# Redistributing the row-maximum units of an attention stage over pipeline slots, and moving a weight split within a slot

## The diff under test

Slots 0 to 3 hold 12, 20, 12 and 4 row units instead of 12, 16, 14 and 6. Slot 1 takes eight units of batch 2 (steps 13 to 20) instead of four; slot 2 takes its last four (steps 3 to 6) and then eight of batch 3 (steps 15 to 22); slot 3 the last four of batch 3 (steps 3 to 6). What follows the maxima moves with them: in slot 2 the split of batch 2's maxima goes from step 11 to step 7. The pieces of W2 move within slot 2: ScalarE's casts from steps 1, 3, 5, 7 to 7, 9, 11, 13, and GpSimd's subtractions from steps 2 to 9 to steps 8 to 15.

```diff
-ROW_STEPS = (range(12), [*range(12), *range(13, 17)], [*range(3, 11), *range(17, 23)], range(3, 9))
+ROW_STEPS = (range(12), [*range(12), *range(13, 21)], [*range(3, 7), *range(15, 23)], range(3, 7))
 LAG = 7
...
                         where(diagonal, [[0, TB], [1, P]], 0, -1, ALU.is_ge, 0.0).then_inc(prob_done, 1)
-                    if s == 2 and 2 <= i < 2 + M1:
-                        W2_rest(i - 2)
+                    if s == 2 and 8 <= i < 8 + M1:
+                        W2_rest(i - 8)
...
                     if 2 <= s <= B + 1 and block_step(s, i) == 1:
                         ln_apply(x3, 3, s - 2).then_inc(w_done, 1)
-                    if s == 2 and i in (1, 3, 5, 7):
-                        second_weights(i // 2)
+                    if s == 2 and i in (7, 9, 11, 13):
+                        second_weights((i - 7) // 2)
```

## What the kernel has to compute

```python
x = x + tanh(g_xattn[0]) * fp8_matmul(layernorm(x), ctx)
x = x + tanh(g_ffn[0])   * experts(layernorm(x), ...)          # top 2 of 8 experts, then w3
x = x + tanh(g_xattn[1]) * causal_attention(layernorm(x), ctx, ctx)   # 16 heads of 16
x = x + tanh(g_ffn[1])   * block_ffn(layernorm(x), Wr, br, W1, W2)

# causal_attention: softmax over the keys, with the row maximum subtracted
scores = einsum('bhqd,bhkd->bhqk', q, k) * 16 ** -0.5 ; masked above the diagonal
exp_c  = exp(scores - scores.max(-1))
out    = (exp_c / exp_c.sum(-1)) @ v
# block_ffn: 4 of 16 blocks of 64 hidden features are kept for each token
mask = top4(softmax(x @ Wr.T + br))
h = gelu(x @ W1.T) * mask      # 1024 hidden features
y = h @ W2.T
```

## Baseline

| | |
|---|---|
| time, median of 3 runs | 216.13 us (213.45 to 217.89) |
| the profiled execution: time, span | 214.55 us, 212.8 us |
| mean granted TensorE clock | 0.973 of full speed |
| busy: TensorE, VectorE, ScalarE, GpSimd | 79%, 68%, 57%, 47% |
| chain that ended last, by engine | PE 45%, DVE 28%, ACT 9%, issue 7%, POOL 5% |
| slots as the trace shows them | slot 0 about 69 to 84 us, slot 1 to 104, slot 2 to 136, slot 3 to 162 |

### Profiler output for the unedited kernel

How to read it: one execution, slowest core, us unless ns; L and a number is a source line. 1 busy time by engine, 2 the same in 40 slices (tenths; PEclk the granted TensorE clock), 3 DMA queues, 4 the chain that set the end, 5 groups by cost and what they waited for, 6 DMA issues and landing times.

```text
span 212.8 us, 4751 instructions
## 1 busy us (share of the span) xinstructions
PE 168.2 (79%) x1764; PEld 128.9 (61%) x1765; DVE 143.8 (68%) x405; ACT 121.0 (57%) x210; POOL 99.1 (47%) x176
## 2 busy tenths in 40 slices
PE   0049557877999778896778789699996999978994
PEld 0037345554676355654546349588795787968993
DVE  4988999776498887872769686578475343855312
ACT  2599954765965986875983603663636545320220
POOL 7861013102649365467489405753257533650451
PEclk9999987999999999999999599999999999999998
DMA  6787999323000000500000000000100000000001
GB/s 180 215 288 226 121 106 112 42 60 145 3 0 2 5 0 3 202 0 8 0 0 3 5 3 0 2 2 3 32 25 0 3 25 25 3 0 25 31 0 49
DMA packets 6207, 10.39 MB, mean 49 GB/s; under 512 B 1670, under 2 KB 5158, under 8 KB 5801
## 3 DMA queue, kind: packets, MB, share of 16 engines
q1 hardware_dynamic: 5033, 9.04, 18.7%
q10 hardware_dynamic: 1088, 1.05, 1.6%
q0 software_dynamic: 64, 0.00, 0.1%
HBM read 6.75 MB, written 1.05 MB: 37 GB/s over the span
## 4 chain that ended last, share of the span: by engine, by line
PE 45%; DVE 28%; ACT 9%; issue 7%; POOL 5%; DMA 3%; SPq 1%; POOLq 0%; DVEq 0%; ACTq 0%
PE PS L1406 7%; PE PS L1399 5%; PE PS L1338 5%; DVE negm L937 4%; PE PS L1237 4%; PE PS L1324 3%; PE PS L1300 3%; DVE bn L738 2%; PE PS L1303 2%; PE PS L1264 2%; DMA x<-in_x 2%; DVE g_h L1029 2%; ACT xn L532 2%; DVE xb L967 2%; PE PS L1372 2%
## 5 line engine op out<-in xcount | busy, mean ns | idle before, releaser
L694 ACT ACTIVATE prob<-PS 128x384 f32<-128x384 f32 x64 | 28.1, 492 | 20.1 <-PE PS L1325 19.7
L515 POOL TENSOR_TENSOR g_l<-cx,g_h 128x256 fp32r<-128x256 f32 x32 | 23.6, 745 | 33.7 <-DVE g_h L1029 33.7
L937 DVE TENSOR_REDUCE negm<-PS 128x2 f32<-128x512 f32 (+1 forms) x48 | 31.9, 687 | 10.3 <-PE PS L1303 9.4
L397 POOL TENSOR_SCALAR_AFFINE_SELECT prob<-prob 128x256 f32<-128x256 f32 x64 | 25.3, 410 | 24.1 <-ACT prob L694 24.1
L711 ACT ACTIVATE cx<-PS 128x256 f32<-128x256 f32 x32 | 12.3, 385 | 38.1 <-PE PS L1399 27.1
L425 POOL TENSOR_TENSOR rstd<-vare,half_neg 128x2 f32<-128x2 f32 x16 | 11.2, 699 | 23.4 <-DVE vare L734 23.3
L1406 PE MATMUL PS<-W_h,g_h 128*128 128x256 f32 x64 | 19.9, 311 | 2.6 <-ACT cx L711 2.4
L1029 DVE CAST g_h<-cx 128x256 fp32r<-128x256 f32 x32 | 11.0, 350 | 14.7 <-ACT cx L711 14.4
L1300 PE MATMUL PS<-caus_b,ident_b 128*128 128x256 bf16 (+1 forms) x48 | 15.3, 319 | 4.8 <-DVE negm L937 3.7
L1399 PE MATMUL PS<-wT_h,W_h 128*128 128x256 f32 x64 | 17.9, 280 | 0.0
L1399 PE MATMUL PS<-wT_h,W_l 128*128 128x256 f32 x64 | 17.9, 280 | 0.0
(11 more groups left out here) (204 smaller groups left out, 475.6 us busy)
## 6 DMA issues: line engine op xcount, KB each, us to landing
swT_s<-in_swT SPq DMA_DIRECT2D x1, 2048.0 KB, 7.9
kst<-prob SPq DMA_DIRECT2D x4, 512.0 KB, 14.3
x<-in_W1T SPq DMA_DIRECT2D x1, 1024.0 KB, 4.8
x<-in_W2T SPq DMA_DIRECT2D x1, 1024.0 KB, 4.9
out<-x SPq DMA_DIRECT2D x8, 128.0 KB, 1.8
x<-in_x ACTq DMA_DIRECT2D x2, 256.0 KB, 4.5
x<-in_x SPq DMA_DIRECT2D x2, 256.0 KB, 4.1
cx<-in_ctx SPq DMA_DIRECT2D x2, 256.0 KB, 6.4
```

Of the source, the lines that this page charges most:

```text
L397: return nc.gpsimd.affine_select(out=ap, in_=ap, pattern=pattern, base=base, channel_multiplier=mul, compare_op=op, fill=fill)
L515: nc.gpsimd.tensor_tensor(g_l[:, m, :], gT[:, n % 2, :], g_h[:, m, :].bitcast(F32), ALU.subtract).then_inc(g_low, 1)
L694: nc.scalar.activation(prob[:, u % NPROB, :], PS[:, 3 + u % 2, 0:S + P], ACT.Exp, scale=ATT_SCALE).then_inc(exp_done, 1)
L937: nc.vector.tensor_reduce(to, PS[:, n % 2, :].rearrange("p (h k) -> p h k", k=keys), AX.X, ALU.max, negate=True).then_inc(max_done, 1)
```

## Measured

New time over old: 1.0132, so slower.

The changed kernel takes 218.82 us (median of 4 runs, 217.26 to 219.51) against 215.47 us for the kernel before (4 runs beside them). The ratio is 1.0132, 95% interval 1.0079 to 1.0186: slower by 1.3%. The forecast was 213.8 us, 210.5 to 217.3. Both kernels vary by 1 to 2% from run to run, so a ratio leaves out the runs that stand more than 1.5% above the fastest of their kernel.

A forecast was written before the change was run, and what follows sets the result against it. Slot 2 was taken as the stage reached most, its row units paced by VectorE. Slot 2's 2.8 us and slot 3's 1 us less, slot 1's 1 us charged, 0.5 us taken off: 216.1 - 2.3 = 213.8 us, range 210.5 to 217.3.

The forecast's parts named there:

- Slot 2 loses two units net, 1.4 us less.: Slot 2: four units leave its crowded early steps, two enter just before its tail; two fewer give 2 x 0.7 = 1.4 us.
- possible bonus of 2 us: Slot 2: should the low clock vanish with the split's stall, another 2 us would go.
- case for a slower time: Stall only moves, VectorE's casts held 2 us twice, low clock longer, slot 1's 2 us unhidden: near 219 us; slower, chance 0.07.
- Slot 3 about 1 us less.: Slot 3, TensorE busy 15.94 of 17 us: two units fewer at some 0.5 us of TensorE each, about 1 us less.
- The split's stall of 1.4 us goes.: Slot 2: split of batch 2's maxima moves to where GpSimd has no W2 work; TensorE's stall of about 1.4 us goes.
- 1 us for slot 1.: Slot 1: four added units, 2 us of TensorE, partly ahead of scores ScalarE waits for; charged 1 us.
- The block choice's casts may be held, 0.5 us.: Slot 2: W2's pieces run beside the block choice on VectorE, whose small casts may be held; 0.5 us taken off the gain.

## Review

### Why the prediction was wrong

The main cause of the measured loss is the new placing of batch 3's row units, eight at the end of slot 2 and four in slot 3, together with TensorE's low clock. With only those units put back (six and six), slot 1 still at twenty and W2's pieces still moved, the kernel took 215.50 us and the ratio to the kernel before was 0.9955 (0.9915 to 0.9996), where the full change had 218.82 us and 1.0132. With idle matmuls (their result is read by nothing) added at the same steps of both orders of work the two were equal: 215.22 us and 0.9932 for the new order, 215.90 us and 0.9933 for the old. So the placing costs nothing net once the low stretches are alike. A long low stretch alone does not bring the loss either: with the units put back one of 10.3 us stood in slot 2, against 6.9 us in the kernel before, and slots 1 and 2 together took less (50.26 against 51.00 us).

The profiles divide the difference of 3.7 us between the spans (216.5 - 212.8). The run of row units at the end of slot 2 starts 2.3 us early; that is the gain. It then takes 3.1 us more (7.63 against 4.51 us). From the end of that run to the second hidden unit 3.29 us go by in place of 2.20, which is 1.1 more. Slot 3 adds 1.0 us and the first part of slot 4 0.8. Together -2.3 + 3.1 + 1.1 + 1.0 + 0.8 = 3.7 us.

What the clock has in this is read from kernels without the low stretch in question. With one idle matmul behind each of the eight units the clock was back by 122 us: the eight took 7.05 us and the way to the second hidden unit 1.99 us, so the longer low stretch is worth 0.6 + 1.3 = 1.9 us. With idle matmuls and no low stretch there, slot 3 took 25.96 us in the new order and 26.44 in the old. So its two fewer units are worth 0.5 us, and its low stretch costs 27.42 - 25.96 = 1.5 us. The low stretch of slot 4 costs 0.8 us (14.63 against 13.80 us). That makes 4.2 us for the clock, and leaves the order of work 0.5 us better. Its early start of 2.3 us is eaten up by the 2.5 us that eight units in a row cost beyond six even with the clock back. Of these, 1.4 us are two units at VectorE's pace of 0.7 us. The remaining 1.1 us were not isolated. In them stand a cast of the block choice on VectorE that takes 0.72 us in place of 0.17, and a wait of TensorE for VectorE behind it (0.55 us in the changed kernel, 0.71 us with the idle matmuls).

Point by point:

- **"Slot 2 loses two units net, 1.4 us less."** This step failed first. Units are not worth the same everywhere in a slot. The four that left, the stall and the 1 us of slot 1 together gave an early start of 2.3 us. The two that entered stand behind the slot's last scores, where nothing runs on ScalarE, and cost 2.1 us at the low clock (7.63 us for eight against 5.50 us for six, both with the clock low throughout). Slots 1 and 2 should have come to 2.8 - 1.0 - 0.5 = 1.3 us less by the forecast; they came to 1.9 us more.
- **The clock as a bystander.** The forecast read a granted clock of 0.75 from 118 to 128 us and used it only as a possible bonus of 2 us, and, in its case for a slower time, as one of several costs. It did not ask what would end the low stretch. In the kernel before it ended at 123.0 us, inside the run of six row units. In the changed kernel it lasted until 129.8 us, through all eight and into the hidden layer. With one idle matmul behind each of the eight units, and nothing else changed, slots 1 and 2 took 51.04 us in place of 52.93, and the median was 216.75 us (ratio 1.0042, 0.9970 to 1.0114).
- **"Slot 3 about 1 us less."** Half that size without a low stretch (0.5 us less), and 1.0 us more in all with it. Here TensorE waits for ScalarE in both kernels (idle times of 0.66 and about 1.0 us), and only in the changed one did the clock fall behind it, at 140.0 us. Idle matmuls at the starts of slots 3 and 4 alone removed both low stretches, and slot 3 took 25.96 us.
- **"The split's stall of 1.4 us goes."** Right: its first cast fell from 2.23 to 0.28 us, and TensorE's wait of 1.38 us is gone. The Trainium skill, page SBUF — State Buffer, section "Who interferes with whom", says that a VectorE operation in a mode with two ports contends with GpSimd and that the one that comes second blocks fully. The cast of 2.23 us agrees in kind: GpSimd was subtracting W2's pieces and selecting in turn. But it lasted through several GpSimd instructions of 0.4 and 0.7 us, and not one. The cast of 0.28 us is not one beside an idle GpSimd either; at 110.37 us GpSimd was in a run of eight selects (108.78 to 111.80 us) and no piece of W2. What exactly frees the cast was not isolated.
- **"1 us for slot 1."** Right: the layer-norm statistics that end slot 1's work start at 106.47 us where they started at 105.48, with slot 1's first exponential at 86.3 us in both.
- **"The block choice's casts may be held, 0.5 us."** Right in size: its cast of the indices takes 0.72 us in place of 0.17. That is a small part of the loss at most. With W2's pieces left at their old steps and only the row units moved that cast took 0.16 us, and the median was 218.87 us, the same as with them moved, though the ratio of 1.0037 (0.9978 to 1.0095) is unclear.

The case that the forecast gave for a slower time ended near 219 us, close to the measured time, and named a longer low clock. But it laid the time mostly on the cast stalls and slot 1, which together turned out at about 1.5 us, so the agreement of its time is luck.

What stays open: how often each of the low stretches occurs in executions without a trace. The same kernel's mean clock varies from run to run, so the 4.2 us hold for single profiles. The median fell by 3.6 us with idle matmuls in all three slots. Whether the clock would fall at 116 us at all without the small matmuls and waits ahead of it was not isolated, nor what W2's pieces moved alone would do. With only the row units moved, the profile shows no early start of the eight units (35.5 us behind slot 1's first exponential, against 32.8 with the pieces moved too and 35.1 before), and a low stretch in slot 2 of 6.9 us only. So its median of 218.87 us may have another make-up than that of the full change.

### What to carry to other kernels

Before moving work off a stretch, look at the granted clock in it and ask what ends the low stretch: a run of TensorE work paced by another engine can keep the clock low (13.7 us here), and dense work behind it is then paid at the low clock (1.51 us in place of 0.86 for one product with the values). Price a moved unit by where it lands; behind the last overlapping work of a slot it costs its full pace (here 1.0 to 1.3 us, where 0.7 had been assumed). When an order of work is to be judged apart from the clock, put the same idle matmuls into both versions and compare those.

### What the runs showed of the hardware

In the changed order of work TensorE's clock goes with the scatter between runs. One and the same kernel, with fillers (idle matmuls) behind the eight row units, ran in 214.1 us at a mean granted clock of 0.973 and in 218.9 us at 0.942. The one with fillers at the starts of slots 3 and 4 ran in 213.5 us at 0.982 and in 220.3 us at 0.930. In the kernel before it does not: that ran in 213.3 us at 0.965 and in 216.4 us at 0.976.

In slot 2 the fall came at 116.1 us in the profile of the changed kernel, and at 108.9 us in that of the kernel with fillers at the starts of slots 3 and 4, which has the same work ahead of it up to there. Ahead of the fall at 116.1 us TensorE was far from idle. It was busy for 6.69 of 8.40 us, and its longest wait was 0.70 us:

```profile
107.70:116.10 8.40, 6.69 (x76) 4.39 (x73) 6.38 (x16) 5.99 (x13) 6.97 (x17) 1.00 0.01 4
```

The Trainium skill, page TensorE: Matmul & The Clock Gate, section "What's actually happening", says that the throttled state is the default and that activity releases it, and that the monitor runs freely and does not restart with a kernel. The clock that came back by 122 us with one idle matmul behind each row unit agrees with the first, the shifting place of the fall with the second.

In the old order, 32 idle matmuls more on the engine that is already the busiest made the kernel faster by 0.7% (ratio 0.9933, 0.9895 to 0.9971).

Two low stretches need not come with the same loss. Slots 1 and 2 took 50.26 us with batch 3's units put back, at a low clock from 117 to 128 us, and 51.00 us in the kernel before with a low clock only from 116 to 123 us. The kernel with the units put back had a mean clock of 0.949 in that profile and took 215.84 us; the kernel before had 0.973 and 214.55 us, the changed one 0.942 and 218.19 us. The mean clock alone does not rank two orders of work.
